# Expert shares moved ahead of the first matmul and sums moved into PSUM, two time-mix sums on TensorE, three pairs per attention loop body

**Profile.** The page is one execution under the profiler, slowest core; times in us unless marked ns, Lnnn a source line. Parts: engine busy times, 40 slices in busy tenths (PEclk is TensorE's granted clock), DMA queues, the critical chain, the costliest instruction groups (busy, mean ns, idle before and its releaser), DMA issues. The chain is left out here.

```text
span 6758.5 us, 177509 instructions
## 1 busy us (share of the span) xinstructions
PE 6100.7 (90%) x63499; PEld 3678.3 (54%) x63499; DVE 4533.3 (67%) x9011; ACT 3263.2 (48%) x6088; POOL 3047.5 (45%) x3036
## 2 busy tenths in 40 slices
PE   7699999999989999999998666669999999999998
PEld 2366666665346666666533222235566555555555
DVE  3577777775237777677523999966777766777666
ACT  5455554555755445445576666633333333333333
POOL 6533333332013333333201878745565555555556
PEclk8799999999999999999998888879999999999999
DMA  3200000000000000000000000000000000000000
GB/s 39 27 2 1 1 1 1 1 1 2 0 10 2 2 2 1 1 1 1 2 0 2 1 1 0 1 12 9 8 8 8 7 8 8 8 8 7 8 8 10
DMA packets 19814, 38.04 MB, mean 6 GB/s; under 512 B 6115, under 2 KB 11075, under 8 KB 18977
## 3 DMA queue, kind: packets, MB, share of 16 engines
q0 software_dynamic: 6336, 5.69, 1.2%
q1 hardware_dynamic: 12768, 22.48, 1.1%
HBM read 14.99 MB, written 13.16 MB: 4 GB/s over the span
## 5 line engine op out<-in xcount | busy, mean ns | idle before, releaser
L1679 POOL TENSOR_TENSOR moe_acc<-moe_acc,moe_scaled 128x512 f32<-128x512 f32 x816 | 1042.8, 1278 | 961.4 <-DVE moe_scaled L1612 928.6
L504 POOL TENSOR_TENSOR scores<-scores,rmax 128x392 f32<-128x392 f32 x768 | 649.7, 846 | 1717.5 <-DVE rmax L777 1717.5
L1502 ACT ACTIVATE moe_hidden<-moe_phid,moe_b 128x512 f32<-128x512 f32 x816 | 561.4, 688 | 1207.7 <-PE moe_phid L1402 1200.0
L669 ACT ACTIVATE pt<-pt_ps 98x512 f32<-98x512 f32 x1024 | 611.0, 597 | 1094.6 <-PE pt_ps L583 1091.7
L1413 PEld LDWEIGHTS moe_pout<-moe_w,moe_hidden 128*64 128x64 f32 x26112 | 847.5, 140 | 526.8 <-issue 322.1
L1413 PE MATMUL moe_pout<-moe_w,moe_hidden 128*64 128x64 f32 x26112 | 967.2, 228 | 28.0 <-DVE moe_hidden L1606 23.9
L1402 PE MATMUL moe_phid<-moe_h,moe_w 64*128 64x512 f32 x3264 | 933.7, 649 | 43.0 <-issue 42.1
L772 DVE TENSOR_TENSOR scores<-pscore,score_bias 128x392 f32<-128x392 f32 x1024 | 577.8, 564 | 485.2 <-PE pscore L568 476.4
L1612 DVE TENSOR_TENSOR moe_scaled<-moe_pout,moe_wt 128x512 f32<-128x512 f32 x816 | 557.0, 683 | 402.4 <-PE moe_pout L1413 402.4
L1606 DVE TENSOR_SCALAR moe_hidden<-moe_phid,moe_b 128x512 f32<-128x512 f32 x816 | 606.2, 743 | 237.0 <-PE moe_phid L1402 235.9
L596 PEld LDWEIGHTS po<-va,pt 98*64 98x64 f32 x16384 | 569.3, 139 | 189.7 <-issue 189.3
(11 more groups left out here) (217 smaller groups left out, 9635.8 us busy)
## 6 DMA issues: line engine op xcount, KB each, us to landing
fused_out<-moe_result SPq DMA_DIRECT2D x102, 126.0 KB
txt_rows<-in_tables,txt_ids POOLq DMA_INDIRECT x198, 3.3
patches<-in_patches SPq DMA_DIRECT2D x16, 196.0 KB, 3.0
score_bias<-in_amask SPq DMA_DIRECT2D x2, 784.0 KB
moe_w<-in_w SPq DMA_DIRECT2D x1, 1024.0 KB, 4.8
attn_w<-in_attn_w SPq DMA_DIRECT2D x2, 320.0 KB
moe_w<-in_w SPq DMA_DIRECT2D x1, 512.0 KB, 5.1
scores<-in_relbias SPq DMA_DIRECT2D x2, 196.0 KB
```

What stands on the lines that cost most here:

```text
L504: nc.gpsimd.tensor_tensor(scores[:, w % 4, :, :], scores[:, w % 4, :, :], rmax[:, w % 4, :].unsqueeze(2).broadcast_to([P, NH, WIN]), ALU.s ...
L669: nc.scalar.activation(pt[:, v % 2, :, :].rearrange("p g q -> p (g q)"), pt_ps[0:2 * WIN, :], ACT.Exp).then_inc(pt_out, 1)
L1502: nc.scalar.activation(hidden[:, e % 2, 0, :], phid[:, i % 3, 0:N], ACT.Relu, bias=b1[:, e:e + 1]).then_inc(hidden_act, 1)
L1679: nc.gpsimd.tensor_tensor(acc[:, buf, :, :], acc[:, buf, :, :], scaled[:, e % 2, :, :], ALU.add).then_inc(acc_out, 1)
```

**Timings so far.**

| | before |
|---|---|
| time, median of 3 | 6774.47 us |
| the profiled execution: time / span | 6760.34 / 6758.5 us |
| busy in the span: TensorE / VectorE / ScalarE / GpSimd | 90% / 67% / 48% / 45% |
| attention, first and second layer (stretches 340 to 1690 and 2040 to 3350 us): TensorE busy | 1306.51 of 1350, 1248.10 of 1310 us |
| time mix (3850 to 4420 us): TensorE / VectorE / ScalarE / GpSimd busy | 363.74 / 523.40 / 361.43 / 450.89 of 570 us; granted TensorE clock 0.82 |
| experts (5000 to 6000 us): TensorE / VectorE / ScalarE / GpSimd busy | 963.34 / 701.18 / 350.05 / 577.47 of 1000 us; granted TensorE clock 0.97 |

**Task.**

```python
# time mix: one recurrence over the tokens of a sequence, per channel
k, v, r = h @ Wk.T, h @ Wv.T, h @ Wr.T             # h is the layer-normed stream
no = max(o, u + k_t)
a, b = exp(o - no), exp(u + k_t - no)
y = (a * p + b * v_t) / (a * q + b)                # p, q, o: running states
x = x + (sigmoid(r) * (layernorm(y) * ln_w + ln_b)) @ Wo.T
# experts: h = layernorm(x); share_e is nonzero for the best two of 16 experts
s = h + sum_e share_e * (relu(h @ W1_e + b1_e) @ W2_e + b2_e)
out = x + layernorm(s) * gamma + beta
```

**Modification.** In the attention the loop over pairs of images has three pairs in its body and two turns in place of one pair and six turns. In the time mix the sums for denominator and numerator are no longer made on VectorE: TensorE adds the two terms of each by two matmuls with the identity into PSUM, at the end of its list in a step; the logarithm and the quotient read PSUM. The projections `k` and `r` share one bank, and `r` waits until ScalarE has copied `k`; the two variances share another. Gain and shift of the second norm go from VectorE to ScalarE; the quotient becomes the last item of VectorE's step.

In the experts the share is multiplied onto the input: GpSimd makes `hs = (h + 1) * share` for every expert, with the share's row spread over 64 partitions by DMA from a row buffer in DRAM. The weights W1 are centred at the start and the bias is folded in with 1/64, so the ones bring in the bias. The down-projections of all experts accumulate in one PSUM bank, which starts from `h` and the second bias; the multiplications by the share on VectorE and the additions on GpSimd are gone. Experts go in pairs: two ups (four matmuls), then the down-projections of the pair before; the `phid` banks are one set of four, which the next pair reuses. For the first four pairs of a chunk ScalarE does three of the four ReLUs.

```diff
             pair_of_batches(0, True, False)
-            with eng.Fori(1, PAIRS - 1) as pair:
-                pair_of_batches(pair, False, False)
+            with eng.Fori(0, (PAIRS - 2) // 3) as t:
+                for k in (1, 2, 3):
+                    pair_of_batches(3 * t + k, False, False)
...
-        pcen, pvar, pk, pv, pr, pcen2, pvar2, pout = (
+        pcen, pvar, pkr, pv, pcen2, pden, pnum, pout = (
             ctx.enter_context(nc.psum_tensor(f"mix_{n}", [P, 512], F32)) for n in
-            "pcen pvar pk pv pr pcen2 pvar2 pout".split())
+            "pcen pvar pkr pv pcen2 pden pnum pout".split())
         weights_in, rates_out, passed = sems("weights_in rates_out passed")
...
             def project(p, c, ready, free):
                 ready(h_out, c)
-                for i, (bank, used, done) in enumerate(((pk, key_out, k_mm), (pv, val_out, v_mm), (pr, er_out, r_mm))):
-                    free(used, c, 1)
-                    nc.tensor.matmul(bank[:, 0:N], weights[:, i, :], h[:, :], start=True, stop=True).then_inc(done, 1)
+                free(er_out, c, 1)
+                nc.tensor.matmul(pkr[:, 0:N], weights[:, 0, :], h[:, :], start=True, stop=True).then_inc(k_mm, 1)
+                free(val_out, c, 1)
+                nc.tensor.matmul(pv[:, 0:N], weights[:, 1, :], h[:, :], start=True, stop=True).then_inc(v_mm, 1)
+                ready(key_out, c)
+                nc.tensor.matmul(pkr[:, 0:N], weights[:, 2, :], h[:, :], start=True, stop=True).then_inc(r_mm, 1)
+            def sums(p, c, ready, free):
+                ready(da_out, c)
+                ready(b1_out, c)
+                free(logden_out, c, 1)
+                nc.tensor.matmul(pden[:, 0:N], kit.ident[:, :], ex[:, c % 2, 3, :], start=True, stop=False)
+                nc.tensor.matmul(pden[:, 0:N], kit.ident[:, :], da[:, :], start=False, stop=True).then_inc(denom_mm, 1)
+                ready(nb_out, c)
+                free(y_out, c, 1)
+                nc.tensor.matmul(pnum[:, 0:N], kit.ident[:, :], nb[:, :], start=True, stop=False)
+                ready(na_out, c)
+                nc.tensor.matmul(pnum[:, 0:N], kit.ident[:, :], na[:, :], start=False, stop=True).then_inc(numer_mm, 1)
...
+                tail = isinstance(p, int) and p == PAIRS // 2 - 1
+                pe.wait_ge(logv_out, at(p, K, min(c + 4, K) if tail else c + 4))
+                nc.tensor.matmul(pvar[:, 0:N], kit.average[:, :], sq2[:, :], start=True, stop=True).then_inc(var2_mm, 1)
 
...
-            steps(pe, (0, center), (3, center_y), (0, variance), (3, variance_y), (0, project), (4, output))
+            steps(pe, (0, center), (3, center_y), (0, variance), (3, variance_y), (0, project), (4, output), (2, sums))
...
             def reciprocal(p, c, ready, free):
 
-                ready(denom_out, c)
-                nc.scalar.activation(denom[:, :], denom[:, :], ACT.Ln).then_inc(logden_out, 1)
+                ready(denom_mm, c)
+                free(recip_out, c, 1)
+                nc.scalar.activation(logden[:, :], pden[:, 0:N], ACT.Ln).then_inc(logden_out, 1)
                 ready(logden_out, c)
                 free(y_out, c, 1)
-                nc.scalar.activation(recip[:, :], denom[:, :], ACT.Exp, scale=-1.0).then_inc(recip_out, 1)
+                nc.scalar.activation(recip[:, :], logden[:, :], ACT.Exp, scale=-1.0).then_inc(recip_out, 1)
...
+            def gain(p, c, ready, free):
+                ready(yn_out, c)
+                free(gated_out, c, 1)
+                nc.scalar.activation(ya[:, :], yn[:, :], ACT.Identity, bias=kit.col("ln_b"),
+                                     scale=kit.col("ln_w")).then_inc(ya_out, 1)
             steps(act, (0, square), (2, output_exponentials), (3, square_y), (0, deviation), (1, state_exponentials),
-                  (3, deviation_y), (2, reciprocal), (0, projected))
+                  (3, deviation_y), (0, projected), (3, gain), (2, reciprocal))
...
-            def denominator(p, c, ready, free):
-                ready(da_out, c)
-                ready(b1_out, c)
-                free(recip_out, c, 1)
-                nc.vector.tensor_tensor(denom[:, :], da[:, :], ex[:, c % 2, 3, :], ALU.add).then_inc(denom_out, 1)
             def quotient(p, c, ready, free):
-                ready(na_out, c)
-                ready(nb_out, c)
-                free(y_out, c, 1)
-                nc.vector.tensor_tensor(numer[:, :], na[:, :], nb[:, :], ALU.add).then_inc(numer_out, 1)
-                ready(numer_out, c)
+                ready(numer_mm, c)
                 ready(recip_out, c)
                 free(cen2_mm, c, 2)
-                nc.vector.tensor_tensor(y[:, c % 2, :], numer[:, :], recip[:, :], ALU.mult).then_inc(y_out, 1)
+                nc.vector.tensor_tensor(y[:, c % 2, :], pnum[:, 0:N], recip[:, :], ALU.mult).then_inc(y_out, 1)
...
-            def gain(p, c, ready, free):
-                ready(yn_out, c)
-                free(gated_out, c, 1)
-                nc.vector.tensor_scalar(ya[:, :], yn[:, :], kit.col("ln_w"), kit.col("ln_b"),
-                                        ALU.mult, ALU.add).then_inc(ya_out, 1)
...
-            steps(dve, (1, maxima), (2, states), (0, project), (2, denominator), (3, norm_y), (3, gain), (0, value), (2, quotient),
-                  (4, output))
+            steps(dve, (1, maxima), (2, states), (0, project), (3, norm_y), (0, value), (4, output), (2, quotient))
...
+    NP, SET = E // 2, 4
+    ACT_BOTH = (0, 1, 2, 3)
+    ACT_PER, DVE_PER = E + len(ACT_BOTH), E - len(ACT_BOTH)
...
+            def write_rows(j, q4):
+                sp.wait_ge(wtt_out, at(j, 1, 1))
+                settled()
+                sp.dma_start(rows[q4 % 2, :, :], wtt[:, :]).then_inc(rows_in, 16)
+                sp.wait_ge(rows_in, at(j, 16, 16))
+                settled()
+            def spread_set(j, q4, s):
+                sp.wait_ge(hs_out, at(j, E, SET * (s - 1)))
+                settled()
+                for b in (0, 1):
+                    first = E * b + SET * s
+                    sp.dma_start(spread[C * b:C * b + C, s % 2, :, :],
+                                 rows[q4 % 2, first:first + SET, :].unsqueeze(0).broadcast_to([C, SET, N])
+                                 ).then_inc(spread_in[s % 2], 16)
...
+            for k in range(4):
+                nc.tensor.matmul(phid[:, k // 2, k % 2, :], kit.center[:, :], raw_w1[:, 512 * k:512 * k + 512],
+                                 start=True, stop=True).then_inc(fold_mm, 1)
...
+            def start_sum(j, q4):
+                pe.wait_ge(dev_out, at(j, 1, -1))
+                dst = [pout[0:BLK, q4 % 2, k * P:(k + 1) * P] for k in range(NBLK)]
+                    nc.tensor.matmul(dst[k], h[:, q4 % 2, b], kit.ident[:, :], start=(k == 0), stop=False)
+                for k, b in enumerate(blocks):
+                    done = nc.tensor.matmul(dst[k], wtt[:, b], w2b[:, :], start=False, stop=False)
+            def up(j, u):
+                pe.wait_ge(hidden_act, at(j, ACT_PER, act_count(u)))
+                pe.wait_ge(hidden_dve, at(j, DVE_PER, dve_count(u)))
+                for e in (2 * u, 2 * u + 1):
+                    pe.wait_ge(hs_out, at(j, E, e + 1))
+                    for b in (0, 1):
+                        half = slice(C * b, C * b + C)
+                        nc.tensor.matmul(phid[:, e % 2, b, 0:N], w1[half, e, :], hs[half, e % 4, :],
+                                         start=True, stop=True).then_inc(up_mm, 1)
+            def down(j, q4, u):
+                pe.wait_ge(hidden_act, at(j, ACT_PER, act_count(u + 1)))
+                pe.wait_ge(hidden_dve, at(j, DVE_PER, dve_count(u + 1)))
+                for e in (2 * u, 2 * u + 1):
+                    for b in (0, 1):
+                        for k, blk in enumerate(blocks):
+                            g = 2 * k + b
+                            for half in (0, 1):
+                                tokens = slice(blk.start + C * half, blk.start + C * half + C)
+                                done = nc.tensor.matmul(pout[C * half:C * half + C, q4 % 2, g * C:(g + 1) * C],
+                                                        hidden[:, e % 4, b, tokens], w2[:, e, :],
+                                                        start=False,
+                                                        stop=((e, g) == (E - 1, G - 1)))
+                    done.then_inc(down_mm, 1)
...
+            def relu(j, u):
+                for e in (2 * u, 2 * u + 1):
+                    for b in ((0, 1) if u in ACT_BOTH and e % 2 else (0,)):
+                        act.wait_ge(up_mm, at(j, 2 * E, 2 * e + b + 1))
+                        act.wait_ge(down_mm, at(j, E, 2 * u - 2))
+                        nc.scalar.activation(hidden[:, e % 4, b, :], phid[:, e % 2, b, 0:N], ACT.Relu).then_inc(hidden_act, 1)
...
+            def relu(j, u):
+                for e in (2 * u, 2 * u + 1):
+                    if not (u in ACT_BOTH and e % 2):
```

(214 more changed lines are left out.)

463 lines of the change are left out of this document (174 added, 289 removed).

**Outcome.** Change in run time: -2.8%.

The changed kernel takes 6582.24 us, the median of 3 runs (6579.34 to 6587.01), against 6774.47 us: the ratio is 0.9717, with a 95% interval of 0.9694 to 0.9739, so 192 us are won. The profiled execution took 6587.01 us (span 6585.2 us) against 6760.34 us.

The account below looks back on a forecast made before the run. TensorE was taken to bound the experts and a closed chain through the quotient the time mix. Separate stages were added: 6774 - 85 (experts) - 10 (attention) + 140 (time mix), about 6820 us, range 6660 to 6940.

Parts of the forecast that it names:

- a chunk could take 41.7 us ... can win at most 3 us: Experts: a chunk of 16 experts takes 44.6 us, undisturbed 41.7; dropping share multiplication and halving switches win at most 3 us.
- 2 us of 51 chunks: Experts: the win taken per chunk, 2 us over 51 chunks, before subtracting 15 us for folded weights and a longer start.
- The gap of 3 us: Experts: the most a chunk could win, from 44.6 us as it ran to 41.7 us undisturbed.
- Halving the switches: Experts: together with dropping the share multiplication, it can win at most 3 us a chunk; not sized alone.
- What was said of the other engines in the experts: Experts: dropping the share multiplication, with halved switches, wins at most 3 us a chunk; new in-order waits give some back.
- 15 were guessed: Experts: a guessed loss of 15 us for the folded weights and a longer start.
- a closed chain appears: Time mix: quotient, VectorE's head, projections, output and identity matmuls form a 16.8 us chain; 2.5 us more for 56 steps, 140 lost.
- The head did shrink, as was guessed: Time mix: less contention with GpSimd may shorten the 7.7 us head of VectorE's step, so 2.5 us more a step was taken.
- may win 10 us: Attention loop: the change there may win 10 us, a guess.
- The strongest way to the other side: Time mix stays at 13.7 us a step, TensorE's clock up, VectorE's head shrinking; experts win 3 us a chunk: near 6630 us.

**Why the prediction was wrong.**

**The outcome.** 6820 us were forecast, slower by 46; the kernel takes 6582 us, 192 us less, because TensorE's list in the experts has fewer changes between kinds of matmul: two experts at a time, the eight matmuls that start a chunk's sum in two groups, the gate in matmuls of another shape. With that list put back nearly as it was, and everything else kept, the kernel takes 1.0048 times the time of before. From the time mix's last gate to the end it is then 240 us longer, of the 268 us that this stretch lost.

**The step that failed: "a chunk could take 41.7 us ... can win at most 3 us".** The floor was built on 2.14 us for an up and a down, and on 7.5 us for the rest of a chunk, both taken from the old order and held for costs of the matmuls. Both fell. The 2.14 us hold a cost of changing over that pairs pay half as often. It can be worked out from the lengths of a series of like matmuls: four ups take 1.06 us and eight 1.91, so a series of ups pays 2 x 1.06 - 1.91 = 0.21 us once; 32 downs take 1.08 us and 64 take 2.02, so a series of downs pays 0.14 us. Eight changes there and back fewer in a chunk are 8 x 0.35 = 2.8 us, times 51 chunks 143 us; putting one expert at a time back into the changed kernel cost 142 us. The rest of a chunk fell too. The eight matmuls that start a chunk's sum took 3.32 us when their two kinds alternated and 2.17 us in four and four (60 us over the stage when that alone was put back), which is 0.19 us for each of six changes. The gate took 1.01 us in four matmuls of 128 tokens and 0.48 us in eight of 64 (27 us, an estimate from the timelines; it was not put back alone). So the term "2 us of 51 chunks" should have been 5.5 us: 44.5 to 38.9 us a chunk, averaged over ten turns of the loop.

The gap of 3 us itself was also read wrongly. The 44.6 us hold the stop at the turn of the experts' loop, 3.1 to 4.3 us in every four chunks before, so about 1 us a chunk. The change leaves these turns as they are, and after it the stops are 4.0 to 4.7 us.

The evidence was in the trace of before. At one place of each chunk two experts' downs stand side by side; in its timeline (start us, us):

```profile
5109.20 2.08 PE L1413 MATMUL moe_pout<-moe_w,moe_hidden 128*64 128x64 f32 x64
5111.21 1.13 PE L1402 MATMUL moe_phid<-moe_h,moe_w 64*128 64x512 f32 x4
```

64 downs take 2.01 us there, where 32 take 1.08. "Halving the switches" was only named; the downs' part of it, 0.15 us eight times a chunk or 61 us in all, could have been priced from that.

The Trainium skill, page TensorEngine Tiling (Array Packing), section Key Properties, says that changing the tiling mode, not just the tile, drains TensorE. Ups use half the rows of the array, downs half its columns, the second bias 32 rows: by that rule each change pays. The traces agree, with 0.14 to 0.21 us each; that draining is the reason is not shown by a run here.

**What was said of the other engines in the experts**, that dropping their work wins little and the new waits give some of it back, fits the runs but is not shown by them: 27 us of the 268 are left once TensorE's order is put back, and one and the same list of the experts took 2010.6 us in one profile and 2033.2 in another. TensorE's waits for VectorE's ReLU, 17.6 us between 5000 and 6600 us before, are gone, and the longer start takes some of the gain away: from the last gate to the first up are 47.7 us in place of 36.6, 11 us where 15 were guessed.

**The time mix, "a closed chain appears": right.** The chain was put at 16.8 us a step and, shaded for less contention, at 2.5 us over 13.66. Measured are 16.0 us on average (878.2 us over 55 steps), 2.3 more than before, and 128 us in all where 140 were forecast; with the old time mix put back the kernel took 0.9509 of the time of before, where the changed kernel takes 0.9717. In one step read line by line the terms come out close: the head of VectorE's step 6.99 us (7.7 forecast), the projections 4.54 (4.2), output and identity matmuls 4.05 (4.3), the quotient 0.69 (0.6). The head did shrink, as was guessed. In 55 of 56 steps the quotient waits for the last identity matmul, 132.9 us in all. That the quotient's place and the sums' place in the lists cause the wait is read from the trace; no run changed one of them alone. VectorE has less to do (321 of 570 us) and the stage is longer. TensorE has more to do and still starts each step's projections slowly, at the lower level of its clock; the stretch of the projections and that of the output and the sums in the step (granted clock third from the end):

```profile
4075.40:4079.90 4.50, 4.50 (x7) 2.10 (x7) 1.31 (x3) 1.78 (x3) 3.32 (x4) 0.52 0.00 0
4080.00:4084.00 4.00, 4.00 (x12) 2.05 (x11) 0.64 (x1) 3.50 (x6) 1.00 (x2) 1.00 0.00 0
```

**The attention loop, "may win 10 us": too small by far.** From the first strip to the last MLP norm the stage is 58 us shorter, and 59 to 73 us longer again with the old loop put back. In the timed runs that kernel was 31 us slower than the changed one, with overlapping intervals. A turn of the loop costs more than its stop. In the trace of before, TensorE around one turn of the loop (timeline):

```profile
614.82 0.93 PE L620 MATMUL pf<-ofm,attn_w 128*128 128x392 f32 x2
618.55 0.60 PE L568 MATMUL pscore<-kx,qbd 64*128 64x196 f32 x4 [2.80 <-issue]
...
626.00 1.02 PE L568 MATMUL pscore<-kx,qbd 64*128 64x196 f32 x4
```

and the stretches ahead of it, behind it and further on, with the granted clock third from the end:

```profile
612.00:617.50 5.50, 3.75 (x48) 2.47 (x46) 2.69 (x6) 2.85 (x6) 2.56 (x4) 1.00 0.02 6
618.00:632.00 14.00, 13.21 (x85) 8.57 (x86) 6.44 (x13) 3.74 (x8) 1.69 (x2) 0.57 0.01 2
632.00:780.00 148.00, 146.68 (x1633) 102.40 (x1631) 112.47 (x226) 77.58 (x153) 49.45 (x65) 0.99 0.00 1
```

TensorE stands for 2.8 us, and then the granted clock averages 0.57 over 14 us, most of it at 1.2 in place of 2.4 GHz: the same scores take 1.02 us in place of 0.60. So a turn costs about 2.8 + 0.43 x 14 = 8.8 us, an estimate from these rows. The first layer's stops for issue (us in total, times, longest), before:

```profile
PE pscore L568 <- issue: 15.1, 6, 3.1
```

and after:

```profile
PE pscore L569 <- issue: 4.3, 2, 3.6
```

One stop of each is at the layer's start (1.07 us before, 0.69 after), so five stops at turns became one. In the second layer, before and after:

```profile
PE pscore L568 <- issue: 14.1, 5, 3.1
PE pscore L569 <- issue: 2.8, 1, 2.8
```

Four turns fewer at 8.8 us are 35 us a layer. From the first strip to the first MLP norm, which spans the first attention layer, the trace shows 1366.4 us before and 1331.5 after, 34.9 us less; the other 23 us lie behind it, with the same loop in the second layer.

**The strongest way to the other side** named the wrong half: it needed the time mix to stay at 13.7 us and gave the experts at most 3 us a chunk. The time mix did lose 2.3 us a step, with a granted clock of 0.83 in its stretch (0.82 before), and the kernel became faster all the same.

**What to carry to other kernels.**

A cadence read from a trace is not a floor of its matmuls: look for a place where the same matmuls come in a longer series, and take the difference as the price of a change. On TensorE group what uses the array in the same way, across independent pieces of work if PSUM has the banks for it; here two experts at a time were worth 142 us and a reordering of eight small matmuls 60 us. When work is moved from the busiest engine to another, follow the in-order lists once around: the time mix lost 128 us although its busiest engine fell from 523 to 321 busy us of 570.

**What the runs showed of the hardware that was not expected.**

- A change between float32 matmuls on half the rows, on half the columns and on the whole array or 32 rows cost TensorE 0.14 to 0.21 us here, with no idle time shown: the matmuls themselves appear longer (two records of a block take 0.42 us by their starts when the kinds alternate, 0.27 in groups of four blocks).
- A loop turn stopped TensorE for about 2.8 us in the attention and, depending on the kernel, 3.0 to 4.7 us in the experts, although some of these kernels have the same code there. Behind the stop the granted clock is at the lower of its two levels for a while: it averaged 0.57 over 14 us in the attention. The cause of the stop was not tested.
- DMAs of 512 KB that spread rows over 64 partitions land 6.3 us after issue (median); with them the core's DMA moved 119 GB/s between 5000 and 6000 us, without idle time ahead of TensorE's downs.
